# A graph layer: U1_1 applied before the product with R, and part of the first threshold search on ScalarE

## The diff under test

g = h U1_0 + R (h U1_1). h U1_1 (`h1`, in XA) is made first, four tiles of it while the layer norm's tiles are turned and seven behind the logits; R multiplies it; h U1_0 is added to it on VectorE (`g_sum`). The tile of R h is no longer turned. In each of the three rounds of the first search ScalarE evaluates three of the eleven tiles, in two passes each (a Relu and a Sign with sums). All steps of R's work but the last two stand ahead of the second choice. h is loaded again from DRAM into XB and split once more (ScalarE high, GpSimd low) for the product with the weights. The low halves of g, U1_0 and U1_1 are made on GpSimd; the low half of h in the layer norm's stage is dropped there.

```diff
-ACT_TILES = 5
+ACT_TILES = (3, 5)
...
-            for j, u in enumerate((u1_0, u1_1)):
-                sp.dma_start(u1_raw(j).rearrange("p (k d) -> p k d", k=KB),
-                             u.rearrange("(k p) d -> p k d", p=P)).then_inc(u_loaded, 16)
+                if i == 5:
+                    sp.dma_start(raw_u1_1().rearrange("p (k d) -> p k d", k=KB),
+                                 u1_1_in.rearrange("(k p) d -> p k d", p=P)).then_inc(u_loaded, 16)
...
+            def load_again(i, loaded):
+                sp.dma_start(nat(XB, 0, i).bitcast(F32), h_d[span(i), :]).then_inc(loaded, 16)
...
+            for i in range(EARLY):
+                load_again(i, again_loaded)
...
+            sp.wait_ge(h0_made, NT)
+            for i in range(EARLY, NT):
+                load_again(i, late_loaded)
...
+            for i in range(2, NT):
+                add_ones(i)
+                if i >= 3:
+                    again_low_part(i - 3)
+                    g_low_part(i - 3)
+            for i in range(NT - 3, NT):
+                g_low_part(i)
+                again_low_part(i)
...
+            def act_evaluate(s, i):
+                R = rows(i)
+                for f, out_ in ((ACT.Relu, m_try), (ACT.Sign, sign_sum)):
...
+                    last = nc.scalar.activation(act_scratch_place(s, R), Et(i), f,
+                                                bias=minus_try[s][0:R, i:i + 1], accum_out=out_[0:R, i:i + 1])
...
+            def first_search(r, k):
+
+                if k == 0:
+                    act.wait_ge(try_made, r + 1)
+                act_evaluate(0, NT - ACT_TILES[0] + k)
+                if k == ACT_TILES[0] - 1:
+                    act_round_done()
...
-                if i in (1, 2):
-                    j = i - 1
-                    nc.scalar.copy(XB[:, 2 * j * HALF:(2 * j + 1) * HALF], u1_raw(j)).then_inc(u1_high, 1)
...
+            for i in range(IN_TURNS, IN_TURNS + 2):
+                h1_high_part(i)
             row_sum(0)
+            spread_roots(0)
             panel_high_part(0)
-
-            spread_roots(0)
+            for i in range(IN_TURNS + 2, NT):
+                h1_high_part(i)
+                if IN_TURNS + 3 <= i < NT - 1:
+                    first_search(0, i - IN_TURNS - 3)
+            u1_0_high_part()
             for i in range(NT):
                 if i + 1 < NT:
                     row_sum(i + 1)
                     panel_high_part(i + 1)
-                if i >= 1:
-                    t_high_part(NT + i - 1)
+                    if i == 1:
+                        first_search(1, 1)
+                    if i in (2, 3):
+                        first_search(2, 2 * (i - 2))
                 act.wait_ge(rR_made, i + 1)
-                product_out(i, rR)
+                r_product_out(i)
+                if i < 2:
+                    first_search(1, 2 * i)
+                if i == 2:
+                    first_search(2, 1)
                 if i >= 1:
                     g_high_part(i - 1)
-            t_high_part(2 * NT - 1)
+                if i < EARLY:
+                    again_high_part(i)
             panel_high_part(NT)
             g_high_part(NT - 1)
+            for i in range(EARLY, NT):
+                again_high_part(i)
...
-                if i in (2, 3):
-                    j = i - 2
-                    dve.wait_ge(u1_high, j + 1)
-                    o = 2 * j * HALF
-                    nc.vector.tensor_tensor(XB[:, o + HALF:o + 2 * HALF], u1_raw(j),
-                                            XB[:, o:o + HALF].bitcast(F32), ALU.subtract).then_inc(u1_low, 1)
...
+            def g_sum(i):
+                dve.wait_ge(product_read, i + 1)
+                dve.wait_ge(h0_made, i + 1)
+                nc.vector.tensor_tensor(gst(1, i), ACC[1][0:rows(i), :], gst(1, i), ALU.add).then_inc(g_summed, 1)
 
             def rg1_step(i):
 
-                if 0 <= i - 2 < NT:
-                    g_low_part(i - 2)
                 if 0 <= i + 1 < NT:
                     row_scale(i + 1)
                     column_sum(i + 1)
                     panel_low_part(i + 1)
                 if 0 <= i - 1 < NT:
-                    t_low_part(NT + i - 1)
+                    g_sum(i - 1)
...
-            PER_STEP = 5
+            h1_low_part(IN_TURNS + 2)
+            H1_AFTER = {1: IN_TURNS + 3, 3: IN_TURNS + 4, 5: IN_TURNS + 5, 7: IN_TURNS + 6}
+            STEPS = (9, 14, 17, 22)
 
             def between0(n):
-                if n % PER_STEP == 0:
-                    rg1_step(n // PER_STEP)
+                if n in H1_AFTER:
+                    h1_low_part(H1_AFTER[n])
+                if n in STEPS:
+                    rg1_step(STEPS.index(n))
 
             search0(between0)
 
 
-            rg1_step(7)
             choose(0, 0)
-            rg1_step(8)
+            for i in range(len(STEPS), NT - 1):
+                rg1_step(i)
             choose(0, 1)
-            rg1_step(9)
             weigh(0, 0)
+            rg1_step(NT - 1)
             choose(0, 2)
-            rg1_step(10)
             weigh(0, 1)
+            panel_low_part(NT)
             rg1_step(NT)
-            panel_low_part(NT)
-            rg1_step(NT + 1)
...
+            def h1_tile(i):
...
+                for th, uh in PASSES:
+                    for k in range(KB):
+                        last = nc.tensor.matmul(h1_bank(i), ht_block(i, th, k), u1_1(uh, k), start=(m == 0),
+                                                stop=(m == 3 * KB - 1))
+                        m += 1
+                last.then_inc(h1_made, 1)
+
             for i in range(NT):
...
-                if i >= BT and i % BT == 1:
+                if i >= BT and i % BT == 0:
                     project_batch(i // BT - 1)
+                if BT <= i < BT + IN_TURNS:
+                    h1_tile(i - BT)
             project_batch(NB - 1)
...
-            def g_tile(i):
...
+            def h0_tile(i):
...
+                for th, uh in PASSES:
+                    for k in range(KB):
+                        last = nc.tensor.matmul(ACC[1][0:R, :], tr(i % 2, th, k)[:, 0:R], u1_0_place(uh, k), start=(m == 0),
+                                                stop=(m == 3 * KB - 1))
+                        m += 1
+                last.then_inc(h0_made, 1)
...
+            for i in range(IN_TURNS, IN_TURNS + 2):
+                h1_tile(i)
             panel_of_adj(0)
+            for i in range(IN_TURNS + 2, NT):
+                h1_tile(i)
+            pe.wait_ge(h1_low, NT)
             for i in range(NT):
                 if i + 1 < NT:
                     panel_of_adj(i + 1)
...
-                    turn_product(NT + i - 1, i - 1)
-                graph_product(i, i % 2, XA, ACC[0], blocks=(NT // 2 + 1 if i else 0, NT)).then_inc(product_made, 1)
+                graph_product(i, i % 2, h1, ACC[0], blocks=(0, NT // 2 + 1))
+                if i == NT - 2:
+                    join_flags(0)
+                if i == NT - 1:
+                    h0_tile(i)
+                graph_product(i, i % 2, h1, ACC[0], blocks=(NT // 2 + 1, NT)).then_inc(product_made, 1)
...
-                if i >= 1:
-                    g_tile(i - 1)
-            pe.wait_ge(g_low, NT - 1)
-            turn_product(2 * NT - 1, NT - 1)
+                if i < NT - 1:
+                    h0_tile(i)
```

More of the change, by code:

```diff
@@ L171, in nat, with u1_1_half, u1_1, u1_0_place @@
             return buf[0:rows(i), o:o + D]
-        def u1(j, half, k):
-            o = (2 * j + half) * HALF + k * D
-            return XB[:, o:o + D]
+        def u1_1_half(half):
+            return PAN[:, 4 * NW - HALF:4 * NW] if half else TR[:, 0:HALF]
+        def u1_1(half, k):
+            return u1_1_half(half)[:, k * D:(k + 1) * D]
+        U1_0_PLACES = ((Q, 0), (Q, D), (PAN, 3 * HALF + 3 * D), (XB, 10 * D), (XB, 9 * D), (XB, 8 * D), (XB, 21 * D),
+                       (XB, 20 * D))
+        EARLY = NT - 3
+        def u1_0_place(half, k):
+            buf, o = U1_0_PLACES[half * KB + k]
+            return buf[:, o:o + D]
+        def raw_u1_0(k):
+            return STG[:, k * D:(k + 1) * D]
+        def h1(half, i):
+            return nat(XA, half, i)
+        def h_again(half, i):
+            return nat(XB, 1 - half, i)
+        def g_rows(half, i):
+            return nat(XB, half, i)
+        def v_rows(half, i):
+            return nat(XA, half, i)
+        def w_rows(half, i):
+            return nat(XB, half, i)
+        def y1_rows(half, i):
+            return nat(XA, half, i)
         def ht(i, half):
@@ L182, in ht, with ht_block @@
             return XB[:, o:o + BT * D].rearrange("p (k t c) -> p t k c", k=KB, t=BT)[:, i % BT]
+        def ht_block(i, half, k):
+            o = (i // BT % 2) * 2 * BT * D + half * BT * D + k * BT * P + i % BT * P
+            return XB[:, o:o + rows(i)]
         def ht_batch(b, half, k, c):
@@ L188, in gnn_kernel, with keys @@
         KO = 4 * HALF
-        def keys(half, a, b):
+        def keys(half, a, b, buf=XB):
```

(110 more changed lines are left out.)

291 lines of the change are left out of this document (152 added, 139 removed).

## What the kernel has to compute

```python
h = jnp.maximum(_layernorm(x, axis=-1), 0.0)
S = S + jnp.eye(n, dtype=X.dtype)              # S = adj, X = h
R = S / jnp.clip(S.sum(axis=1, keepdims=True), 1e-12)
Xf, Xa = (X, X)
for s in range(2):
    A = _adj_from_feats(Xa, W1, W2, W3)        # softmax of logits, cut to the top 90% of each row, softmax again
    Xf = R @ Xf
    Xa = A @ Xa
    Z = Z + (Xf @ U1s[s] + Xa @ U2s[s])
Y = X + Z                                      # then a layer norm with gamma and beta
```

## Baseline

| | before |
|---|---|
| median of 3 runs | 939.09 us (935.51 to 941.43) |
| the profiled execution's own time | 934.74 us |
| its span | 933.0 us |
| busy: TensorE matmul / VectorE / ScalarE / GpSimd | 804.8 / 632.6 / 347.2 / 121.5 us |
| share of the span on the chain that ended last: TensorE / VectorE / ScalarE | 52% / 28% / 9% |

### One profiled run, no edit

How to read it: one execution, slowest core, us unless ns; L and a number is a source line. 1 busy time by engine, 2 the same in 40 slices (tenths; PEclk the granted TensorE clock), 3 DMA queues, 4 the chain that set the end, 5 groups by cost and what they waited for, 6 DMA issues and landing times.

```text
span 933.0 us, 10273 instructions
## 1 busy us (share of the span) xinstructions
PE 804.8 (86%) x3647; PEld 642.2 (69%) x3647; DVE 632.6 (68%) x1270; ACT 347.2 (37%) x516; POOL 121.5 (13%) x156
## 2 busy tenths in 40 slices
PE   2756899999989888988988699987887889999997
PEld 1644688887667777766765487666666667877885
DVE  6466999974648878328877868689889777850000
ACT  4655332323121221235786863024555543330000
POOL 2400100000000000000000000002555620002350
PEclk9987899999998999979998899999888999999999
DMA  8921557453420110346345576510113457936772
GB/s 289 298 60 46 213 199 266 169 229 116 154 77 28 46 46 27 110 162 234 134 154 182 171 262 222 182 58 23 47 58 118 152 163 249 296 112 244 265 257 99
DMA packets 72998, 145.00 MB, mean 155 GB/s; under 512 B 6458, under 2 KB 42526, under 8 KB 67680
## 3 DMA queue, kind: packets, MB, share of 16 engines
q1 hardware_dynamic: 72928, 144.18, 44.8%
HBM read 98.04 MB, written 46.13 MB: 155 GB/s over the span
## 4 chain that ended last, share of the span: by engine, by line
PE 52%; DVE 28%; ACT 9%; issue 5%; DMA 3%; DVEq 1%; SPq 0%; POOL 0%; ACTq 0%
PE ACC L1997 33%; PE ACC L2015 7%; ACT X L1095 5%; DVE X L1578 4%; DVE cand L1568 4%; DVE X L1596 3%; PE ACC L1915 2%; PE BIG L1969 2%; DVE E L1648 2%; PE BIG L1981 2%; PE BIG L1932 2%; DMA PAN<-panels_d 2%; PE ACC L1902 1%; DVE state L1355 1%; ACT E L966 1%
## 5 line engine op out<-in xcount | busy, mean ns | idle before, releaser
L1997 PE MATMUL ACC<-XA,PAN 128*128 128x512 f32 (+3 forms) x1452 | 350.9, 400 | 20.0 <-DMA PAN<-panels_d 9.3
L1997 PEld LDWEIGHTS ACC<-XA,PAN 128*128 128x128 f32 (+3 forms) x1452 | 270.3, 188 | 86.8 <-issue 12.4
L1443 DVE SCALAR_TENSOR_TENSOR X<-E,state 128x1354 bf16<-128x1354 f32 (+1 forms) x69 | 109.3, 1631 | 0.1
L1095 ACT ACTIVATE X<-E,state 128x1354 bf16<-128x1354 f32 (+1 forms) x60 | 84.7, 1414 | 13.7 <-DVE state L1539 13.7
L1997 PE MATMUL ACC<-XB,PAN 128*128 128x512 f32 (+3 forms) x363 | 82.7, 390 | 0.0
L1997 PEld LDWEIGHTS ACC<-XB,PAN 128*128 128x128 f32 (+3 forms) x363 | 66.7, 184 | 15.8
L1009 ACT CAST PAN<-BIG 128x1408 fp32r<-128x1408 f32 x33 | 43.9, 1330 | 75.5 <-PE BIG L1981 75.3
L2202 PE MATMUL ACC<-XB,PAN 128*128 128x512 f32 (+3 forms) x242 | 66.0, 434 | 0.0
L797 POOL TENSOR_TENSOR STG<-STG,AR 128x512 f32<-128x512 f32 x8 | 10.7, 1335 | 414.1 <-DMA STG<-in_x_dram 411.8
L2202 PEld LDWEIGHTS ACC<-XB,PAN 128*128 128x128 f32 (+3 forms) x242 | 51.2, 212 | 13.0
L1023 ACT ACTIVATE STG<-ACC,state 128x512 f32<-128x512 f32 (+1 forms) x22 | 15.1, 688 | 114.2 <-PE ACC L1997 61.5
(11 more groups left out here) (265 smaller groups left out, 1121.8 us busy)
## 6 DMA issues: line engine op xcount, KB each, us to landing
PAN<-panels_d SPq DMA_DIRECT2D x22, 1408.0 KB, 6.3
panels_d<-PAN SPq DMA_DIRECT2D x11, 1408.0 KB, 5.7
E<-panels_d SPq DMA_DIRECT2D x8, 1408.0 KB
AR<-in_adj_dram SPq DMA_DIRECT2D x10, 677.0 KB, 6.1
E<-in_adj_dram SPq DMA_DIRECT2D x10, 640.0 KB
ht_d<-XB SPq DMA_DIRECT2D x22, 256.0 KB, 3.5
XB<-ht_d SPq DMA_DIRECT2D x11, 512.0 KB, 4.5
xat_d<-XB SPq DMA_DIRECT2D x11, 512.0 KB, 3.5
```

The source lines that it names most:

```text
L1095: last = nc.scalar.activation(X[0:R, N + 8:2 * N + 8].bitcast(BF16)[:, o:o + N], Et(i), f, bias=minus_try[0:R, i:i + 1], accum_out=out_[0: ...
L1443: nc.vector.scalar_tensor_tensor(out=scratch(len(evaluated))[0:R, :], in0=Et(i), scalar=t_try[0:R, i:i + 1], in1=Et(i), op0=ALU.is_gt, op1 ...
L1997: last = nc.tensor.matmul(acc[0:R, :], pan(slot, ph)[0:c, k * P:k * P + R], nat(rhs, rh, k), start=(m == 0), stop=(m == n - 1))
```

## Timing with the edit

The edit cost 1.3% of the run time.

| | before | after |
|---|---|---|
| median | 939.08 us of 4 runs (935.51 to 941.43) | 950.99 us of 4 runs (944.47 to 954.59) |
| ratio to before, 95% interval | | 1.0129 [1.0073, 1.0184] |
| span of the profiled execution | 933.0 us | 949.6 us |
| logits start | 53.68 | 64.08 |
| first product with R starts | 97.50 | 128.48 |

The kernel became slower by 1.3%, about 12 us. The last rows of the table hold it: the second product with the weights starts 16.1 us later and the span is 16.6 us longer, so what follows has kept its length. The first choice comes 14 us earlier, and all that waits for R's sums comes later.

The account below looks back on a forecast made before the run. TensorE was taken to set the first step's time, VectorE's search interleaved. The last R product 32 - 18 - 7 = 7 us earlier, plus 14 to 18 us less behind it, gave about 24 us: 915 us, range 898 to 934.

Parts of the forecast that it names:

- A tile of R 3.2 us shorter, 11.5 us: R's products: no turning and half the U1 products beside R save 3.2 us a tile, 32 us over ten tiles.
- 7 us charged for three engines waiting for one another: First search: tries, panel copies and narrowing wait for one another in fixed order on three engines, costing 7 us.
- R's products start 18 us later: Ahead of R's products: h U1_1 delays their start from 97.50 us by 18 us, 4 us of it ahead of the logits.
- Nine evaluations moved to ScalarE: First search: ScalarE takes nine of 33 evaluations, 14.7 us off VectorE.
- the rival of the prediction: ScalarE, waiting in order for each try, holds back panel copies and R's products: 948 us; slower by over 1%, chance 0.09.
- The gap from the last product with R to the weights, 31 us, down to 13 to 17: Behind R's last product: sums of g ahead of the choices and no turning save 14 to 18 us.
- The sentence on the other side: ScalarE's waiting holds back R's products and new work ahead of them is paid in full: 948 us; slower chance 0.09.

## Looking back

### Why the prediction was wrong

The prediction said 915 us, 24 us faster; the kernel became 12 us slower, 950.99 us.

Two of its steps failed: it priced the work moved to GpSimd at nothing, and it took R's products as set by TensorE.

The main cause of the slowdown is the work moved to GpSimd. The low halves of g, of U1_0 and of the second copy of h run on GpSimd beside VectorE's first search, and a GpSimd instruction of 1.3 us holds the VectorE instructions that it meets: 0.17 us became 1.2 to 1.35 us, an evaluation of 1.63 us became 2.5 us. With these GpSimd instructions cut to a few columns (which leaves most of the low halves out) or moved behind the search, the search took 68.8 us instead of 78.2, and the kernel 939.46 us, a ratio of 1.0037 [1.0006, 1.0068] to before, where the whole change had 1.0129 [1.0073, 1.0184]. With 22 such instructions added to the kernel before, and nothing else of the change, that kernel took 947.92 us, 1.0105 [1.0063, 1.0147].

That explains most of the loss, not the missing gain of 24 us. Step by step:

- **A tile of R 3.2 us shorter, 11.5 us.** Right as a duration, and measured as such (206.06 to 217.59 us) once the search was over. Wrong as a sum over ten tiles. During the search and the first choice behind it, R's products go at the pace of VectorE, which splits their panels and adds up g between evaluations in a fixed order: the first five tiles took 15.5 us each, 20 us more than forecast, against 7 us charged for three engines waiting for one another. With GpSimd kept off they still took 13.4 us each (128.18 to 195.27 us). The step that failed is taking R's products as set by TensorE. They were so before, with TensorE busy for 77.5 of 77.5 us from 97.5 to 175 us. In the changed kernel TensorE stood idle for 14.0 of the five tiles' 77.6 us, 12.0 us of it waiting for VectorE's sums of g, a term that the change itself put there, while VectorE waited for no engine until the search was over.
- **R's products start 18 us later.** They started 31 us later. The stretch ahead of the logits, with four tiles of h U1_1 in it, became 10.4 us longer and not 4 (logits from 64.08 instead of 53.68). The seven tiles behind the logits were stretched, since VectorE makes their low halves between evaluations: TensorE waited 7.6 us for them. Brought forward by 8.8 us, by halves made ahead of a search that then began 10.6 us later, the start gained nothing: the second product waited 15.7 us for VectorE, and the fifth choice came 2 us later.
- **Nine evaluations moved to ScalarE.** Right in direction. Taking the share back cost 8.0 us at the fifth choice (957.70 us). The worry behind the rival of the prediction, ScalarE holding back the panels, did not hold for the changed kernel, but did when the steps were set more densely: then VectorE waited three times 4 us for ScalarE, and the kernel took 961.55 us.
- **The gap from the last product with R to the weights, 31 us, down to 13 to 17.** The gap was misread: 285.67 us is the start of the second product with the weights; the first ran at 270.32 us before. From the end of the last product with R to the second with the weights the kernel before took 31 us and the changed one 22 us (279.22 to 301.40), 9 us less instead of 14 to 18. Part of it was lost because the first product with the weights waited twice for GpSimd's last low halves and took 12.2 us instead of 7.8. The order of the choices adds little: the second choice set one step earlier moved the fifth by 4.3 us.

Measured, the sum is: start 31.0 us later, ten tiles 9.1 us shorter, the last product 2.9 us longer (products with U1_0 now stand in its middle), the gap 8.7 us shorter: 16.1 us, against 16.6 us in the span. The forecast had 18 us later, 25 us shorter with its 7 us of charge, nothing, and about 16 us shorter; so the ten tiles missed by 16 us, the start by 13, the gap by 7 and the last product by 3. With GpSimd kept off the ten tiles took 128.3 us, 20.5 us less than before, and the start was as late as in the changed kernel.

The sentence on the other side, which gave 948 us, had the time nearly right by luck. It blamed ScalarE's waiting in order, and undoing ScalarE's share made the kernel slower; only its other half, that the new work ahead of R's products is paid in full, came near, as these products started 31 us later.

Open: what the four tiles of h U1_1 ahead of the logits cost by themselves was not tried; where the 0.4% that is left with GpSimd kept off comes from was not tried either; and whether some joint order of VectorE and ScalarE would bring R's products through the search at 11.5 us a tile was tried in one way only, which failed.

### What to carry to other kernels

Work moved to an idle engine is not free when that engine holds the busy one: before moving small splits from VectorE to GpSimd, look at what VectorE does in that stretch, and count the time that it is held. Here a short VectorE instruction with its operands in SBUF that met a GpSimd split of 1.3 us lost up to 1.2 us, an evaluation 0.9 us. When TensorE's work in a stretch is shortened, ask which engine hands it its panels, in what order, and at what pace; the new pace is that of the slower of the two. And find the first instruction behind the last sum in the timeline, not in the chain of waits alone, which may skip work that nobody waited for.

### What the runs showed of the hardware

The small VectorE instructions paid most. Instructions on 11 columns, 0.17 us each when alone, met GpSimd's 128x512 subtractions one for one and took 1.2 to 1.35 us each; of the 9.4 us by which the search shortened with GpSimd kept off, only 2.6 us lay in the evaluations. The hold is mutual: a GpSimd subtraction of 128x512 took 1.3 us alone and 2.6 us beside evaluations. A VectorE instruction with a single SBUF input can be held too (the cast at 127.99 us, 1.28 us), while the split of a panel, with one input in PSUM and one in SBUF, kept its 1.62 us beside GpSimd.
